# Centring folded into the second weight, and the second product taken from the uncentred row sums

**Trace summary.** How to read it: one execution, slowest core, us unless ns; L and a number is a source line. 1 busy time by engine, 2 the same in 40 slices (tenths; PEclk the granted TensorE clock), 3 DMA queues, 4 the chain that set the end, 5 groups by cost and what they waited for, 6 DMA issues and landing times.

```text
span 1950.2 us, 15165 instructions
## 1 busy us (share of the span) xinstructions
PE 1810.7 (93%) x4959; PEld 903.7 (46%) x4959; DVE 1692.3 (87%) x1903; ACT 1670.0 (86%) x1379; POOL 76.5 (4%) x126
## 2 busy tenths in 40 slices
PE   6877779798999898999999999999999999999995
PEld 3423324343444343444444444444444566666663
DVE  6998999999998999998989998999994687877787
ACT  8999999999999999999999999999992465555554
POOL 0000000000000000000000000000000000000001
PEclk9999989899999999999999999999999999999997
DMA  8555556676767666666666575666757999999993
GB/s 348 194 181 192 195 208 234 222 272 238 295 252 270 218 261 237 232 255 256 243 236 251 209 260 205 240 248 222 260 220 260 332 365 365 359 384 371 372 347 115
DMA packets 76063, 508.32 MB, mean 261 GB/s; under 512 B 9312, under 2 KB 10208, under 8 KB 18016
## 3 DMA queue, kind: packets, MB, share of 16 engines
q1 hardware_dynamic: 66240, 475.49, 65.4%
q0 software_dynamic: 9760, 31.99, 4.7%
HBM read 491.45 MB, written 15.99 MB: 260 GB/s over the span
## 4 chain that ended last, share of the span: by engine, by line
PE 43%; ACT 31%; DVE 13%; issue 12%; DMA 0%; SPq 0%; ACTq 0%; DVEq 0%; POOL 0%
PE acc L899 16%; ACT wt L418 10%; ACT wt L430 10%; ACT wt L424 8%; PE acc L993 7%; PE acc L928 7%; PE acc L940 3%; DVE wt L610 3%; PE acc L983 3%; DVE pair_lo L791 3%; PE acc L985 3%; PE acc L984 3%; DVE wt L604 2%; ACT pair_hi L494 1%; DMA pair<-in_adj 0%
## 5 line engine op out<-in xcount | busy, mean ns | idle before, releaser
L899 PE MATMUL acc<-wt,msg 128*128 128x512 f32 x2048 | 943.9, 609 | 97.3 <-DVE wt L610 97.3
L604 DVE SCALAR_TENSOR_TENSOR wt<-pair,wt 128x2048 f32<-128x2048 f32 x256 | 586.1, 2289 | 106.3 <-ACT wt L424 103.8
L899 PEld LDWEIGHTS acc<-wt,msg 128*128 128x128 f32 x2048 | 390.8, 195 | 602.4 <-issue 478.9
L610 DVE SCALAR_TENSOR_TENSOR wt<-pair,wt 128x2048 f32<-128x2048 f32 x256 | 584.7, 2284 | 0.0
L418 ACT ACTIVATE wt<-pair 128x2048 f32<-128x2048 f32 x256 | 485.3, 1896 | 9.3 <-PE acc L899 8.2
L424 ACT ACTIVATE wt<-wt 128x2048 f32<-128x2048 f32 x256 | 488.2, 1907 | 5.3
L430 ACT ACTIVATE wt<-wt 128x2048 f32<-128x2048 f32 x256 | 485.0, 1895 | 0.0
L791 DVE TENSOR_TENSOR pair_lo<-pair,pair_hi 128x1024 fp32r<-128x1024 f32 x174 | 210.1, 1219 | 76.7 <-ACT pair_hi L494 75.5
L928 PE MATMUL acc<-pair,tan 128*128 128x512 f32 x504 | 226.6, 592 | 0.0
L993 PE MATMUL acc<-pair,tan 128*128 128x512 f32 x440 | 196.2, 592 | 0.0
L494 ACT ACTIVATE pair_hi<-pair 128x1024 fp32r<-128x1024 f32 x174 | 174.8, 1048 | 16.3 <-PE acc L985 13.7
(11 more groups left out here) (156 smaller groups left out, 740.0 us busy)
## 6 DMA issues: line engine op xcount, KB each, us to landing
pair<-in_adj SPq DMA_DIRECT2D x398, 1024.0 KB, 5.6
other<-in_adj SPq DMA_DIRECT2D x51, 1024.0 KB, 6.9
early_sums<-part POOLq DMA_DIRECT2D x29, 256.0 KB, 5.5
part<-early_sums POOLq DMA_DIRECT2D x29, 256.0 KB, 6.7
x_in<-in_x_cols POOLq DMA_DIRECT2D x16, 256.0 KB, 5.8
tan<-in_x_cols SPq DMA_DIRECT2D x4, 1024.0 KB, 13.4
x_rows<-row POOLq DMA_DIRECT2D x16, 256.0 KB, 3.3
x_in<-x_rows POOLq DMA_DIRECT2D x16, 256.0 KB, 6.3
```

What stands on the lines that cost most here:

```text
L604: v.scalar_tensor_tensor(buf, pair[b % NA][:, :, :], 0.5, buf, ALU.subtract, ALU.mult).then_inc(z_ready, 1)
L610: v.scalar_tensor_tensor(buf, pair[b % NA][:, :, :], 1.0, buf, ALU.is_lt, ALU.mult).then_inc(w_ready, 1)
L899: last = mm(acc0[odd][:, :], msg[:, b, t, :], wt[b % NX][:, t, :], start=(b == 0 and t == 0), stop=(b == NB - 1 and t == T - 1))
```

**Old kernel.**

| | value |
|---|---|
| time, median of 3 | 1952.87 us (1952.82 to 1952.93) |
| span of the profiled execution | 1950.2 us |
| TensorE matmul busy | 1810.7 us (93%) |
| VectorE busy | 1692.3 us (87%) |
| ScalarE busy | 1670.0 us (86%) |
| busy from 500 to 700 us: TensorE, VectorE, ScalarE | 192.1, 183.4, 194.7 us |
| busy from 1100 to 1300 us: TensorE, VectorE, ScalarE | 198.7, 182.7, 196.7 us |
| last exponential of the first stage (L430) ends | 1467.4 us |
| last product of layer 0 (L899) ends, first late job (L993) starts | 1481.4 us |
| two uneventful starts of L418, one block apart | 916.28 and 921.83 us |
| TensorE busy from 1600 to 1900 us | 297.0 us |

**Task.**

```python
weights = jnp.where(dist < 1.0, jnp.exp(-(1.0 / dist - 1.0) ** 2 / 0.5), 0.0)   # 8192 x 8192, from adj
x = _layernorm(x + weights @ (x @ W + B))                                       # layer 0
...
mx = x @ m.T                                       # layer 1, hyperbolic: mobius_matvec, m is the second weight
res = jnp.tanh(mxn / xn * _artanh(sc * xn)) * mx / (mxn * sc)
...
h = proj(mobius_add(h, hyp_bias, C_IN), C_IN)
x_tangent = logmap0(h, C_IN)
support_t = adj @ x_tangent
...
x = _layernorm(x + _L1_gnn_ref(...))
```

**Modification.** The sums are multiplied by the second weight before they are centred and normalised. The centring matrix is multiplied into that weight once, at the start; the product with the folded weight follows the centring product at once, in one group of eight small products with one semaphore. The transposes of the normalised row, their copy and their wait go. The reciprocal deviation is multiplied into q(9) and into the two squared norms, which go to ScalarE together. The pieces of the lift are given other places: on ScalarE 10, 11, 12, 14, 15 become 6, 7, 9, 12, 13. `early_jobs` is given other costs; with them it puts 116 jobs in the first stage, and 140 remain (86 split, 54 plain).

```diff
-    lift = {0: 0.9, 5: 0.5, 6: 0.9}
+    lift = {0: 2.0}
...
-                if b == 10:
+                if b == 6:
                     act.wait_ge(norms_ready, i + 1)
...
-                if b == 11:
+                if b == 7:
                     act.wait_ge(clip_ready, i + 1)
...
-                if b == 12:
+                if b == 9:
                     act.wait_ge(arg_ready, i + 1)
...
-                if b == 14:
+                if b == 12:
                     act.wait_ge(sum_ready, i + 1)
...
-                if b == 15:
+                if b == 13:
                     act.wait_ge(sumclip_ready, i + 1)
...
+                dve.wait_ge(fold_done, 1)
+                v.tensor_copy(w1c_sb[:, :], mx_ps[:, 1, 0:P + 1]).then_inc(fold_ready, 1)
...
                 if k == 5:
                     after_mark()
-                    mark(v.tensor_tensor(sq[:, :, :], row[:, :, :], row[:, :, :], ALU.mult))
+                    link(v.tensor_tensor(sq[:, :, :], row[:, :, :], row[:, :, :], ALU.mult))
+                    v.tensor_reduce(q(4), sq[:, :, :], AX, ALU.add).then_inc(var_ready, 1)
                 if k == 6:
-                    after_mark()
-                    v.tensor_reduce(q(0), sq[:, :, :], AX, ALU.add).then_inc(var_ready, 1)
+                    v.tensor_copy(s[:, 17, :].rearrange("p (k t) -> p k t", k=2), mx_out[:, :, :, P])
+                    mark(v.tensor_copy(mx[:, :, :].rearrange("p (k t) f -> p k t f", k=2), mx_out[:, :, :, 0:P]))
+                if k == 7:
+                    after_mark()
+                    mark(v.tensor_tensor(sq[:, :, :], mx[:, :, :], mx[:, :, :], ALU.mult))
                 if k == 8:
+                    after_mark()
+                    mark(v.tensor_reduce(q(5), sq[:, :, :], AX, ALU.add))
...
+                if k == 11:
+                    after_mark()
+                    link(v.tensor_tensor(q(31), q(3), q(3), ALU.mult))
+                    both = q(31).to_broadcast([P, 2, T])
+                    link(v.tensor_tensor(q(14, 2), q(4, 2), both, ALU.mult))
+                    v.tensor_scalar(q(14, 2), q(14, 2), MIN_NORM2, None, ALU.max).then_inc(norms_ready, 1)
+                if k == 12:
                     v.tensor_tensor(row[:, :, :], row[:, :, :], wide(3), ALU.mult).then_inc(x1_ready, 1)
...
                 if k == 13:
-                    dve.wait_ge(x1_turned, i + 1)
-                    v.tensor_copy(x1_t[:, :, :], turned[:, :, :]).then_inc(x1t_ready, 1)
...
-                if k == 18:
-                    after_mark()
-                    v.tensor_scalar(q(5), q(31), MIN_NORM2, None, ALU.max).then_inc(norms_ready, 1)
-                if k == 20:
                     dve.wait_ge(roots_ready, i + 1)
                     v.tensor_scalar(q(10), q(8), ART_MAX, None, ALU.min)
                     v.tensor_tensor(q(11), q(7), q(6), ALU.subtract).then_inc(clip_ready, 1)
-                if k == 22:
+                    mark(v.tensor_tensor(q(9), q(9), q(3), ALU.mult))
+                if k == 16:
...
-                if k == 28:
+                if k == 25:
                     dve.wait_ge(sumroot_ready, i + 1)
                     v.tensor_scalar(q(27), q(25), BALL, None, ALU.min).then_inc(sumclip_ready, 1)
...
+            def lift(i):
+
+                pe.wait_ge(o_ready, i + 1)
+                for t in range(T):
+                    mm(turned[:, t, :], o_t[:, t, :], center_sb[:, :], start=True, stop=True)
+                for t in range(T):
+                    last = mm(mx_out[:, t // 2, t % 2, :], o_t[:, t, :], w1c_sb[:, :], start=True, stop=True)
+                last.then_inc(o_turned, 1)
...
+            mm(mx_ps[:, 1, 0:P + 1], center_sb[:, :], w1c_sb[:, :], start=True, stop=True).then_inc(fold_done, 1)
+            pe.wait_ge(fold_ready, 1)
```

More of the change, by code:

```diff
@@ L23 @@
 TINY_R = 1e-18
-PLACE, MX_SLACK, W_SLACK = 5.68, 0.0, 7.0
+PLACE, W_SLACK = 5.68, 7.0
 EXTRA_ROW = {4: NB - 1, 5: NB - 2, 6: NB - 1}
@@ L46, in in_time @@
             ready = k * place
[L47 to L51, removed]
+            start = max(start, ready) + product + lift.get(k % NB, 0.0)
             if start > ready + W_SLACK:
@@ L127 @@
 PRE_LINKS = 8
-LIFT_LINKS = 26
+LIFT_LINKS = 27
 def gnn_kernel(nc, x_cols, adj, w0, b0, w1, w1_cols, b1, eye, center, x1_dram, part_dram, out):
@@ L238, in gnn_kernel @@
         x1_ready = sem("x1_ready")
-        x1_turned = sem("x1_turned")
-        x1t_ready = sem("x1t_ready")
-        mx_done = sem("mx_done")
+        fold_done = sem("fold_done")
+        fold_ready = sem("fold_ready")
         norms_ready = sem("norms_ready")
@@ L436, in lift @@
                     act.wait_ge(var_ready, i + 1)
-                    chained(nc.scalar.activation(q(1), q(0), ACT.Ln, scale=1.0 / P, bias=LN_EPS), i * 2 + 3)
+                    chained(nc.scalar.activation(q(1), q(4), ACT.Ln, scale=1.0 / P, bias=LN_EPS), i * 2 + 3)
                     nc.scalar.activation(q(2), q(1), ACT.Exp, scale=-0.5).then_inc(rstd_ready, 1)
-                if b == 10:
+                if b == 6:
                     act.wait_ge(norms_ready, i + 1)
-                    chained(nc.scalar.activation(q(6, 2), q(4, 2), ACT.Ln), i * 2 + 4)
+                    chained(nc.scalar.activation(q(6, 2), q(14, 2), ACT.Ln), i * 2 + 4)
                     nc.scalar.activation(q(8), q(6), ACT.Exp, scale=0.5)
                     nc.scalar.activation(q(9), q(7), ACT.Exp, scale=-0.5).then_inc(roots_ready, 1)
-                if b == 11:
+                if b == 7:
                     act.wait_ge(clip_ready, i + 1)
@@ L641, in lift @@
                     after_mark()
-                    mark(v.tensor_tensor(sq[:, :, :], row[:, :, :], row[:, :, :], ALU.mult))
+                    link(v.tensor_tensor(sq[:, :, :], row[:, :, :], row[:, :, :], ALU.mult))
+                    v.tensor_reduce(q(4), sq[:, :, :], AX, ALU.add).then_inc(var_ready, 1)
                 if k == 6:
+                    v.tensor_copy(s[:, 17, :].rearrange("p (k t) -> p k t", k=2), mx_out[:, :, :, P])
+                    mark(v.tensor_copy(mx[:, :, :].rearrange("p (k t) f -> p k t f", k=2), mx_out[:, :, :, 0:P]))
+                if k == 7:
                     after_mark()
-                    v.tensor_reduce(q(0), sq[:, :, :], AX, ALU.add).then_inc(var_ready, 1)
+                    mark(v.tensor_tensor(sq[:, :, :], mx[:, :, :], mx[:, :, :], ALU.mult))
                 if k == 8:
+                    after_mark()
+                    mark(v.tensor_reduce(q(5), sq[:, :, :], AX, ALU.add))
+                if k == 9:
                     dve.wait_ge(rstd_ready, i + 1)
-                    v.tensor_scalar(q(30), q(0), 1.0 / P, LN_EPS, ALU.mult, ALU.add)
+                    v.tensor_scalar(q(30), q(4), 1.0 / P, LN_EPS, ALU.mult, ALU.add)
                     mark(v.scalar_tensor_tensor(q(31), q(2), -0.5, q(2), ALU.mult, ALU.mult))
-                if k == 9:
+                if k == 10:
                     after_mark()
@@ L654, in lift @@
                     mark(v.scalar_tensor_tensor(q(3), q(30), 1.5, q(2), ALU.add, ALU.mult))
-                if k == 10:
-                    after_mark()
-                    v.tensor_tensor(row[:, :, :], row[:, :, :], wide(3), ALU.mult).then_inc(x1_ready, 1)
-                    mark(v.tensor_tensor(q(30), q(0), q(3), ALU.mult))
                 if k == 11:
                     after_mark()
-                    link(v.tensor_tensor(q(31), q(30), q(3), ALU.mult))
-                    v.tensor_scalar(q(4), q(31), MIN_NORM2, None, ALU.max)
-                if k == 13:
-                    dve.wait_ge(x1_turned, i + 1)
-                    v.tensor_copy(x1_t[:, :, :], turned[:, :, :]).then_inc(x1t_ready, 1)
[L666 to L670, removed]
-                    after_mark()
[L672 to L675, removed]
-                if k == 18:
-                    after_mark()
-                    v.tensor_scalar(q(5), q(31), MIN_NORM2, None, ALU.max).then_inc(norms_ready, 1)
-                if k == 20:
+                    link(v.tensor_tensor(q(31), q(3), q(3), ALU.mult))
[3 more added lines that the diff above has]
+                if k == 12:
+                    v.tensor_tensor(row[:, :, :], row[:, :, :], wide(3), ALU.mult).then_inc(x1_ready, 1)
+                if k == 13:
                     dve.wait_ge(roots_ready, i + 1)
@@ L682, in lift @@
                     v.tensor_tensor(q(11), q(7), q(6), ALU.subtract).then_inc(clip_ready, 1)
-                if k == 22:
+                    mark(v.tensor_tensor(q(9), q(9), q(3), ALU.mult))
+                if k == 16:
                     dve.wait_ge(art_ready, i + 1)
+                    after_mark()
                     link(v.tensor_tensor(q(15), q(12), q(13), ALU.subtract))
                     v.tensor_tensor(q(15), q(15), q(14), ALU.mult).then_inc(arg_ready, 1)
-                if k == 24:
+                if k == 19:
                     dve.wait_ge(tanh_ready, i + 1)
@@ L695, in lift @@
```

(22 more changed lines are left out.)

**Effect.** Slower: a run takes 2.7% more time than it did.

The changed kernel takes 2006.28 us (2005.92 to 2007.63, four runs) against 1952.9 us: 1.0273 times as long, 95% interval 1.0258 to 1.0287, 53.4 us slower. The profiled execution's span is 2004.1 us, against 1950.2.

What follows compares the result with a forecast made beforehand. ScalarE and TensorE were taken to bound the first stage, TensorE alone the second. New waits of 75 us, less 16.5 and some 7, gave 51; less 6 in the second stage, 45 us slower: 1996 us predicted, range 1965 to 2015.

Steps and rivals of the forecast that it cites:

- three places in each row: First stage: ScalarE's pieces 6, 7 and 13 wait for VectorE results written behind masks 5, 6 and 12; 5 us a row.
- The size of the waits: First stage, ScalarE: 2.3 us at piece 6, 1.7 at piece 7, 1.0 at piece 13; 75 us in 15 rows.
- The old waits as a reserve: First stage: ScalarE's 16.5 us of old recurring waits on other engines vanish and are taken off the loss.
- TensorE would trail 7 us less: End of first stage: TensorE, 14 us behind ScalarE before, then trails some 7 us less, taken off the loss.
- The second stage: TensorE's alone: it loses one plain job of 3.43 us and one split job of 2.75, 6.2 us together.
- The way to the other side: VectorE far enough ahead for short waits, TensorE pacemaker, old waits and two late jobs saved: about 1943 us; faster 0.12.

**Why the prediction was right, and where it missed.**

- **Main cause.** The prediction had the kernel slower because ScalarE would have to wait for VectorE at three places in each row, and that is what happened. In the first stage ScalarE takes 5.55 us for a plain block and has almost no free time. Between the large passes of the blocks it does small pieces of the lift, the work that turns the sums of the row before into a tangent row. The change put three of these pieces at the last block at which their inputs can be had: VectorE writes them behind the mask of the block before, and ScalarE, which carries out its instructions in order, stands still. The waits measured 34.0, 25.6 and 15.6 us over 15 rows, 75.2 us. With these three pieces one block later and all else of the change kept, the kernel took 1937.66 us instead of 2006.28; and the kernel before, with only the matching VectorE pieces moved behind the masks, went from 1952.34 to 1994.01. The Trainium skill says the same of the machine in "Trainium Architecture — The Big Picture", section "Inside one NeuronCore": each engine has its own instruction stream, and they meet only through semaphores. By that rule a wait stops whatever stands behind it, and the trace agrees: the large pass L419 starts 0.45 us after the small piece is released, and VectorE idles 2.41 us for it in its turn.
- **The size of the waits.** 75 us had been estimated (2.3, 1.7 and 1.0 us a row), and 75.2 came (2.27, 1.71 and 1.04). The working behind it held: 0.9 us because the mask ends that long behind the logarithm, and on top the small work ahead of the mask and between it and the semaphore. The first piece is the least even of the three, 2.0 to 2.8 us from row to row, with VectorE's delay ahead of the mask; no number stood behind the estimate of that delay, so that the mean came out so close is in part luck.
- **The old waits as a reserve.** ScalarE's waits of the kernel before, 16.5 us, were to vanish behind the new ones. The wait for the variance (8.3 us) vanished and the wait for a free buffer fell from 8.2 to 0.9: 15.6 us, so the size held. The reason held only for the buffers. The variance wait is also absent when the three pieces are moved one block later and the new waits are gone, and in the kernel before with VectorE's three pieces moved behind the masks 5.9 of its 8.3 us stayed. So it went mainly by something else that the change does to the lift. VectorE now sums the squares half a step earlier (k = 5 for k = 6), which would fit, but no run took that alone.
- **The step that failed: TensorE would trail 7 us less.** TensorE ends the first stage behind ScalarE, and the sum took 7 us off the loss because this distance would shrink; no row was given for the 7 us. Before, it was 1481.4 - 1467.4 = 14.0 us, after 1540.9 - 1527.6 = 13.3: 0.7 us less, not 7. TensorE does catch up at the first two waits: in the last row it stood idle 2.27 us for the mask of block 7. But from that mask on it has nine groups of layer 0 and six early jobs (products of layer 1 done in the first stage) of 3.43 us each, 51.5 us, and 1.8 us more as the first group took 5.23; the 53.3 us to its first late job hold no idle time. ScalarE needs 5.55 us for a block where a group and a job take 6.87, so the distance grows again, and only the third wait, 1.04 us, falls in this part. It agrees that in the kernel before with the late results, whose pieces lie in later blocks (10, 11 and 15), the distance fell to 10.4 us; no run took this alone. The term is most of the miss: the sum was 45 us (the time given, 1996 us, has 43), measured were 53.4, and 6.3 of these 8.4 us are here.
- **The second stage.** 6.2 us were to be saved by one plain and one split job that it no longer does; it fell from 468.8 to 463.2 us, by 5.6.
- **The way to the other side** (VectorE far enough ahead for short waits, about 1943 us) did not come, as VectorE had no lead: in the last row it began the mask of block 5 at 1470.41, 1.8 us after its input was ready. But with the three pieces moved one block later the saved waits and jobs did give 1937.66 us: 8.9 us of old waits less on ScalarE and 5.7 us less in the second stage, together 14.6 of the 14.7 us by which it beat 1952.34. That way also had TensorE as the pacemaker, and this did not show.

**What to carry to other kernels.**

When two engines with in-order streams exchange small pieces between large passes, write down for each piece the last large pass on the other engine that must end ahead of it. A result that comes behind that pass costs the pacemaker the rest of the pass in every row, here 0.9 us plus every small operation on the way; one block of slack made it free. An operation removed elsewhere buys little if shortening the chain is used to tighten these places. Here fewer instructions (15023 for 15165) and less busy time of VectorE (1682.4 us for 1692.3) and ScalarE (1667.7 for 1670.0) went with a kernel that was 53.4 us slower; the same change with one block of slack at the three pieces was 14.7 us faster than the kernel before.

**What the runs showed of the hardware that was not expected.**

A short idle time of TensorE can cost more than its own length. In the timeline of TensorE of the changed kernel:

```profile
1467.93 3.70 PE L891 MATMUL acc<-wt,msg 128*128 128x512 f32 x8 [0.98 <-DVE wt L607]
...
1487.64 5.40 PE L891 MATMUL acc<-wt,msg 128*128 128x512 f32 x8 [2.27 <-DVE wt L607]
1492.87 3.60 PE L909 MATMUL acc<-pair,tan 128*128 128x512 f32 x8
```

and the granted clock (third number from the end) in the stretch behind that idle time and in the next:

```profile
1487.60:1492.80 5.20, 5.16 (x8) 2.23 (x9) 4.14 (x4) 5.20 (x5) 0.00 (x0) 0.67 0.45 191
1492.90:1499.70 6.80, 6.80 (x17) 3.01 (x16) 5.54 (x8) 6.77 (x5) 0.00 (x0) 1.00 0.77 308
```

After 0.98 us of idle time four products take 3.54 us from start to start; after 2.27 us they take 5.23, at a mean granted clock of 0.67, that is partly at 1.2 GHz and partly at 2.4, and then all is at 2.4 again. But the length of the idle time does not decide it alone. Two idle times of almost the same length, in the rows that stream around 731 and 1398 us, with the granted clock behind each:

```profile
731.04 3.70 PE L891 MATMUL acc<-wt,msg 128*128 128x512 f32 x8 [2.11 <-DVE wt L607]
...
1397.97 5.40 PE L891 MATMUL acc<-wt,msg 128*128 128x512 f32 x8 [2.12 <-DVE wt L607]
```

```profile
731.00:734.50 3.50, 3.46 (x8) 1.63 (x9) 2.73 (x2) 3.50 (x3) 0.00 (x0) 1.00 0.99 419
1397.90:1403.10 5.20, 5.13 (x8) 2.22 (x9) 4.42 (x3) 5.17 (x4) 0.00 (x0) 0.67 0.88 372
```

The four products at 731.04 take 3.54 us from start to start, the four at 1397.97 take 5.23; what decides between the two no run here shows. "TensorE: Matmul & The Clock Gate" of the Trainium skill, section "What's actually happening", says that a clock gate passes pulses to the array by how busy it has been; the trace agrees in that the slower products follow an idle time, though not every idle time is followed by them. Here ScalarE's pace hides most of this, except at the end of the stage, where it adds to TensorE's backlog.
